# Attention and routed FFN on one core: group sums left in PSUM, epsilon, power and minus-mean on GpSimd, x1 of row tile 3 before the choice

**Profiler page.** How to read it: one execution, slowest core, us unless ns; L and a number is a source line. 1 busy time by engine, 2 the same in 40 slices (tenths; PEclk the granted TensorE clock), 3 DMA queues, 4 the chain that set the end, 5 groups by cost and what they waited for, 6 DMA issues and landing times.

```text
span 290.4 us, 3997 instructions
## 1 busy us (share of the span) xinstructions
PE 276.2 (95%) x1340; PEld 219.9 (76%) x1340; DVE 197.5 (68%) x451; ACT 139.3 (48%) x252; POOL 71.3 (25%) x78
## 2 busy tenths in 40 slices
PE   8899897999999998999999999999999999999992
PEld 3666666678677777899988888888888888888871
DVE  3689999899899989787574553476754443443441
ACT  4664944936948078637843732432332332332300
POOL 3433293294361045312720000004100000000022
PEclk9999999999999999999999999999999999999999
DMA  6991865963791322400000000001200000000002
GB/s 206 380 373 58 301 242 196 347 254 112 257 349 55 135 87 61 144 1 20 8 4 0 2 0 0 0 0 72 74 1 0 0 0 0 0 0 0 2 34 111
DMA packets 14592, 28.23 MB, mean 97 GB/s; under 512 B 1320, under 2 KB 2088, under 8 KB 14576
## 3 DMA queue, kind: packets, MB, share of 16 engines
q1 hardware_dynamic: 13120, 24.02, 23.2%
q0 software_dynamic: 1456, 4.00, 4.5%
HBM read 21.59 MB, written 6.43 MB: 96 GB/s over the span
## 4 chain that ended last, share of the span: by engine, by line
PE 80%; DVE 12%; ACT 4%; issue 2%; POOL 0%; POOLq 0%; ACTq 0%
PE E L1058 12%; PE E L1059 12%; PE E L1060 12%; PE X L1058 8%; PE X L1059 7%; PE X L1060 7%; PE P L1059 5%; PE P L1060 5%; PE P L1058 5%; PE P L1128 2%; DVE bn L684 1%; PE P L1084 1%; DVE xrow L706 1%; DVE nmax L674 1%; DVE attT_lo L715 1%
## 5 line engine op out<-in xcount | busy, mean ns | idle before, releaser
L533 ACT ACTIVATE att<-E,b1c 128x512 f32<-128x512 f32 (+1 forms) x32 | 21.1, 660 | 53.3 <-PE E L1060 53.3
L469 ACT ACTIVATE w_hi<-w_raw 128x512 fp32r<-128x512 f32 (+1 forms) x40 | 25.1, 630 | 35.5 <-PE P L1060 35.1
L396 POOL DMA_INDIRECT out<-xrow,id_put x8 | 8.5, 1067 | 131.7 <-DVE xrow L955 130.3
L909 DVE TENSOR_TENSOR w_lo<-w_raw,w_hi 128x512 fp32r<-128x512 f32 x32 | 22.1, 690 | 14.1 <-ACT w_hi L469 14.1
L904 DVE TENSOR_TENSOR w_lo<-w_raw,w_hi 128x512 fp32r<-128x512 f32 x32 | 22.0, 687 | 6.7 <-ACT w_hi L466 6.1
L1058 PE MATMUL E<-xT_hi,w_hi 128*128 128x512 f32 x64 | 24.9, 389 | 0.0
L1059 PE MATMUL E<-xT_lo,w_hi 128*128 128x512 f32 x64 | 24.9, 389 | 0.0
L1060 PE MATMUL E<-xT_hi,w_lo 128*128 128x512 f32 x64 | 24.9, 389 | 0.0
L466 ACT ACTIVATE w_hi<-w_raw 128x512 fp32r<-128x512 f32 (+1 forms) x40 | 24.7, 622 | 0.0
L335 POOL TENSOR_TENSOR xT_lo<-xT_raw,xT_hi 128x512 fp32r<-128x512 f32 x16 | 20.4, 1291 | 14.2 <-ACT xT_hi L420 14.1
L1058 PE MATMUL E<-attT_hi,w_hi 128*128 128x384 f32 (+1 forms) x64 | 23.5, 366 | 0.0
(11 more groups left out here) (272 smaller groups left out, 712.2 us busy)
## 6 DMA issues: line engine op xcount, KB each, us to landing
xT_raw<-in_xT SPq DMA_DIRECT2D x4, 1024.0 KB, 7.1
xrow<-in_x SPq DMA_DIRECT2D x4, 1024.0 KB, 9.3
w_raw<-in_w1T SPq DMA_DIRECT2D x4, 1024.0 KB, 9.8
w_raw<-in_w2T SPq DMA_DIRECT2D x4, 1024.0 KB, 11.7
out<-xrow SPq DMA_DIRECT2D x16, 256.0 KB, 3.4
ctx_raw<-in_ctxT SPq DMA_DIRECT2D x2, 512.0 KB, 8.0
ctx_raw<-in_ctxT SPq DMA_DIRECT2D x2, 256.0 KB, 3.4
hot<-in_ctxT SPq DMA_DIRECT2D x1, 512.0 KB, 4.7
```

The lines of the kernel that those rows point to most:

```text
L396: pool.indirect_dma_start(out_rows[:, :], bass.IndirectOffsetOnAxis(ap=id_put[:, r:r + 1], axis=0), xg[:, r, :], None, bounds_check=N - 1, ...
L469: act.activation(w2_hi[:, slot], w2_raw[:, bass.ds(f, 1), :].rearrange("p a h -> p (a h)"), ACT.Copy).then_inc(done, 1)
L533: act.activation(g[:, slot, cols], h_ps[slot][:, cols], ACT.Gelu, bias=b1c[:, bass.ds(f, 1)]).then_inc(gelu_ok, 1)
L909: dve.tensor_tensor(w2_lo[:, slot], w2_raw[:, bass.ds(f, 1), :].rearrange("p a h -> p (a h)"), f32(w2_hi[:, slot]), ALU.subtract).then_inc ...
```

**Timings so far.**

| what | value |
|---|---|
| time, median of 3 | 292.76 us (292.67 to 292.87) |
| the profiled execution's own time | 292.13 us |
| its span in the profile | 290.4 us |
| TensorE matmul busy | 276.2 us (95%) |
| VectorE busy | 197.5 us (68%) |
| ScalarE busy | 139.3 us (48%) |
| GpSimd busy | 71.3 us (25%) |
| granted TensorE clock | 1.0 of full, the whole span |
| busy from 20 to 50 us | TensorE 26.9, VectorE 28.7, ScalarE 17.3, GpSimd 14.5 us |
| busy from 96 to 120 us | TensorE 22.1, VectorE 22.0, ScalarE 13.9, GpSimd 9.4 us |

**Task.**

```python
def ffn(hidden):                       # E = 8 experts, K = 2, CAP = 128, H = 512, F = 2048
    x = hidden.reshape(-1, 512)        # 2048 tokens
    probs = softmax(x @ router_w.T)
    top_p, top_i = top_k(probs, 2)
    expert = top_i.T.reshape(-1)       # all first choices, then all second choices
    pos = (running count of the token's expert) - 1
    keep = pos < CAP
    buf = zeros(E * CAP, 512).at[expert * CAP + pos].set(x[token], mode='drop')
    h = gelu(buf @ w1.T + b1) @ w2.T + b2
    return zeros_like(x).at[token].add(where(keep, h[dest], 0) * top_p)

def xattn(t, ctx):                     # per batch: t is 512 x 512, ctx 512 x 256
    q, k = ctx @ Wq.T + bq, ctx @ Wk.T + bk
    return t @ softmax(q @ k.T).T      # x_m = t attention^T

x = x + xattn(layernorm(x), ctx)       # x is 4 x 512 x 512, float32, eps = 1e-5
x = x + ffn(layernorm(x))
```

**Patch.** The grouped sums of the logits are written to columns 16 to 31 of each 128 of the same PSUM bank instead of the SBUF tile `lg2`, and `logits_max` reads them there; it runs right behind `take_l`, and the semaphore that frees the bank (`g4_ok`) is now raised after the logits are put together. Adding epsilon, the power and minus the mean times the scale are four dependent instructions of GpSimd (`scales`), each waiting for the one before; VectorE's instructions for them and the semaphores between are gone. `x1` of row tile 3 stands between `logits_max` and `choice`, no longer behind both. Declarations are left out below.

```diff
...
+        lg_ps = L_ps[:, :].rearrange("p (t g) -> p t g", t=LT)[:, :, 2 * E:4 * E]
         pos_ps = Pb[0][:, 0:2 * E * NT]
...
-            def power(out_ap, in_ap, done):
-                pool.tensor_tensor(out_ap, in_ap, half_neg[:, 0:in_ap.shape[1]], ALU.pow).then_inc(done, 1)
+            pchain = Chain(pool, pool_chain)
+            def scales(stats, rs_ap, nm_ap, done):
+                pchain(pool.tensor_scalar(nm_ap, stats[:, :, 1], EPS, None, ALU.add))
+                pchain(pool.tensor_tensor(rs_ap, nm_ap, half_neg[:, 0:nm_ap.shape[1]], ALU.pow))
+                pchain(pool.tensor_tensor(nm_ap, stats[:, :, 0], rs_ap, ALU.mult))
+                pool.tensor_scalar(nm_ap, nm_ap, -1.0, None, ALU.mult).then_inc(done, 1)
...
                 pool.wait_ge(var_ok, nb + 1)
-                power(rstd[:, LT * nb:LT * nb + LT], var_eps[:, :], rstd_ok)
+                if nb >= 1:
+                    pool.wait_ge(xadj_ok, LT * nb)
+                scales(mv, rstd[:, LT * nb:LT * nb + LT], nmr[:, :], nmr_ok)
                 lo_xT(nb, LT - 1)
...
                     pool.wait_ge(varf_ok, 1)
-                    power(rsf[:, 0:1], vef[:, 0:1], rsf_ok)
+                    scales(mvf[:, 0:1], rsf[:, 0:1], nmf[:, 0:1], nmf_ok)
...
                 pool.wait_ge(varf_ok, r + 1)
-                power(rsf[:, r:r + 1], vef[:, r:r + 1], rsf_ok)
+                scales(mvf[:, r:r + 1], rsf[:, r:r + 1], nmf[:, r:r + 1], nmf_ok)
             for r in range(TB, RT):
...
                 pool.wait_ge(varf_ok, rows_step(r) + 1)
-                power(rsf[:, r:r + 2], vef[:, r:r + 2], rsf_ok)
+                scales(mvf[:, r:r + 2], rsf[:, r:r + 2], nmf[:, r:r + 2], nmf_ok)
             pool.wait_ge(table_out, 16)
...
                 chain(ins)
+                if b >= 1:
+                    dve.wait_ge(nmr_ok, b)
                 for t in range(LT):
                     ins = dve.bn_aggr(mv[:, t, :], bn[:, t, :])
-                chain(ins)
-                dve.tensor_scalar(var_eps[:, :], mv[:, :, 1], EPS, None, ALU.add).then_inc(var_ok, 1)
-            def mean_x(b):
-                dve.wait_ge(rstd_ok, b + 1)
-                if b >= 1:
-                    dve.wait_ge(xadj_ok, LT * b)
-                dve.scalar_tensor_tensor(out=nmr[:, :], in0=mv[:, :, 0], scalar=-1.0, in1=rstd[:, LT * b:LT * b + LT],
-                                         op0=ALU.mult, op1=ALU.mult).then_inc(nmr_ok, 1)
+                ins.then_inc(var_ok, 1)
...
                 dve.wait_ge(g4_done, b + 1)
-                dve.tensor_reduce(lg2[:, b % 2], by_group(L_ps, 2 * E), AX.X, ALU.add).then_inc(g4_ok, 1)
+                chain(dve.tensor_reduce(lg_ps, by_group(L_ps, 2 * E), AX.X, ALU.add))
...
                 tiles = slice(LT * b, LT * b + LT)
+                dve.wait_ge(nmr_ok, b + 1)
+                chain(dve.tensor_tensor(lgt[:, :, :], lg_ps[:, :, 0:E],
+                                        rstd[:, tiles].unsqueeze(2).to_broadcast([P, LT, E]), ALU.mult))
+                dve.tensor_tensor(raw[:, tiles, :], lgt[:, :, :], lg_ps[:, :, E:2 * E], ALU.add).then_inc(g4_ok, 1)
                 dve.wait_ge(g4_ok, b + 1)
-                chain(dve.tensor_tensor(lgt[:, :, :], lg2[:, b % 2, :, 0:E],
-                                        rstd[:, tiles].unsqueeze(2).to_broadcast([P, LT, E]), ALU.mult))
-                chain(dve.tensor_tensor(raw[:, tiles, :], lgt[:, :, :], lg2[:, b % 2, :, E:2 * E], ALU.add))
                 for t in range(LT * b, LT * b + LT):
...
                     ins = dve.bn_aggr(mvf[:, r, :], bnf[:, r, :])
-                chain(ins)
-                dve.tensor_scalar(vef[:, rs[0]:rs[-1] + 1], mvf[:, rs[0]:rs[-1] + 1, 1], EPS, None, ALU.add).then_inc(varf_ok, 1)
-            def mean_rows(rs):
-                dve.wait_ge(rsf_ok, rows_step(rs[0]) + 1)
-                rr = slice(rs[0], rs[-1] + 1)
-                dve.scalar_tensor_tensor(out=nmf[:, rr], in0=mvf[:, rr, 0], scalar=-1.0, in1=rsf[:, rr],
-                                         op0=ALU.mult, op1=ALU.mult).then_inc(nmf_ok, 1)
+                ins.then_inc(varf_ok, 1)
...
                 softmax_norm(nb, 1)
-                if nb == 1:
-                    mean_x(0)
-                elif b >= 0:
+                if b >= 1:
                     x1(b, 0)
...
                     take_l(b)
-                    logits(b)
+                    logits_max(b)
                     x1(b, 3)
+                    choice(b)
                 if b == 0:
                     stats_rows([0])
-                if b == 1:
-                    mean_rows([0])
                 if nb >= 1 and not last:
                     split_qk(nb + 1, 0)
-                if nb:
-                    mean_x(nb)
                 if last:
...
                 dve.wait_ge(rtab_in, 16 * RT)
+                dve.wait_ge(nmf_ok, rows_step(RT - 1) + 1)
                 dve.tensor_tensor(pr[:, :, :], rtab[:, :, 0:E], rsf[:, :].unsqueeze(2).to_broadcast([P, RT, E]),
...
             stats_rows([2])
-            mean_rows([1])
             stats_rows([3])
-            mean_rows([2])
             early_g(2)
-            mean_rows([3])
             lo_w1(0, 0, 0)
...
                         stats_rows([r, r + 1])
-                    if not end and f == 1:
-                        mean_rows([r, r + 1])
                     if not end and f == 2:
                         stats_rows([r + 2, r + 3])
-                    if not end and f == 3:
-                        mean_rows([r + 2, r + 3])
                     if not end and f in (2, 4):
```

More of the change, by code:

```diff
@@ L125, in build @@
         mv = sb("mv", [P, LT, 2])
-        var_eps = sb("var_eps", [P, LT])
         rstd = sb("rstd", [P, NT])
@@ L132, in build @@
         grw = sb("grw", [P, HC, GW])
-        lg2 = sb("lg2", [P, 2, LT, 2 * E])
         lgt = sb("lgt", [P, LT, E])
@@ L161, in build @@
         mvf = sb("mvf", [P, RT, 2])
-        vef = sb("vef", [P, RT])
         rsf = sb("rsf", [P, RT])
@@ L225, in build @@
         attT_done, attT_hi_ok, attT_lo_ok = sem("attT_done"), sem("attT_hi_ok"), sem("attT_lo_ok")
-        var_ok, rstd_ok, nmr_ok, xadj_ok = sem("var_ok"), sem("rstd_ok"), sem("nmr_ok"), sem("xadj_ok")
+        var_ok, nmr_ok, xadj_ok, pool_chain = sem("var_ok"), sem("nmr_ok"), sem("xadj_ok"), sem("pool_chain")
         xm_done, x1_done = sem("xm_done"), sem("x1_done")
@@ L236, in build @@
         xg_in = [sem(f"xg_in{r}") for r in range(RT)]
-        varf_ok, rsf_ok, xn_ok, xgT_done, xgT_hi_ok, xgT_lo_ok = (sem("varf_ok"), sem("rsf_ok"), sem("xn_ok"), sem("xgT_done"),
+        varf_ok, xn_ok, xgT_done, xgT_hi_ok, xgT_lo_ok = (sem("varf_ok"), sem("xn_ok"), sem("xgT_done"),
                                                                  sem("xgT_hi_ok"), sem("xgT_lo_ok"))
```

**Predicted.** The prediction took TensorE, busy for 95% of the span, to bound the kernel. Removed waits gain 2.7 us and the later third row tile costs 1.1 us: 292.8 - 2.7 + 1.1 = 291.2 us, range 289.6 to 292.9 us.

**Outcome.** Change in run time: -1.3%.

The changed kernel took 288.97 us (median of 4 runs, 288.58 to 289.21) against 292.74 us before (292.67 to 292.87): the ratio is 0.987, 95% interval 0.9855 to 0.9886. Measured again, with five rounds on another occasion, it took 289.65 us (288.75 to 289.93) against 292.65 us, ratio 0.9891 (0.9862 to 0.9921). The gain is 3.8 us in the first measurement and 3.0 us in the second; the forecast was 1.6 us.

What follows compares the result with a forecast made beforehand.

Steps and rivals of the forecast that it cites:

- The direction and the place: Between 20 and 50 us: three TensorE waits behind VectorE, 3.1 us in all, shrink or vanish; chance of faster 0.77.
- The stretching of VectorE's small products, and that an operand in PSUM stops it: VectorE beside GpSimd's large subtraction: logits' product and sum swell from 0.19 to 1.31 and 1.25 us; PSUM operand stops it.
- The gain at the softmax rows: TensorE's 0.74 us wait for the softmax rows: 0.3 us gained, as GpSimd's next subtraction is pushed against the softmax scaling.
- The gain at x1 of row tile 3 and k_lo: TensorE's waits of 1.36 us for x1 of row tile 3 and 1.03 us for k_lo both vanish.
- What removes the 1.03 us before k_lo's product: TensorE's wait for k_lo: logits' sums in PSUM and x1 of row tile 3 ahead of the choice make it vanish.
- The share of the order of x1 and choice: VectorE's queue: x1 of row tile 3 ahead of the choice helps remove the waits of 1.36 and 1.03 us.
- The third gathered row tile 1.1 us later: Near 111 to 117 us: three successive GpSimd chains of some 1.7 us delay it 1.1 us (0.6 to 1.6), nothing absorbing it.

**Why the prediction was wrong.**

**The main cause.** The kernel is faster because VectorE's queue between 26 and 44 us is shorter and TensorE no longer waits for it. Small VectorE instructions, 0.15 to 0.2 us unhindered, had stretched to 1.0 to 1.4 us each there, to the end of GpSimd's streaming subtractions. Over that part of attention TensorE's own sequence, measured between the same two instructions, fell from 36.58 to 33.06 us: 3.52 us. With the group sums moved to PSUM as the only change it fell by 1.40 us, and the time from 292.65 to 291.22 us. With epsilon and minus-mean of the attention batches put back on VectorE in the changed kernel it grew by 1.92 us again, and the time from 289.65 to 291.30 us (that trace lost another 0.93 us later, at the row tiles). Moving those products is the larger part, the sums in PSUM the other: 1.40 + 1.92 = 3.32 of 3.52 us. Putting the sums alone back in SBUF cost 1.23 us of the same stretch.

**The direction and the place: right.** The prediction named three TensorE waits as what the change removes: 0.74 us for the softmax rows, 1.36 us for x1 of row tile 3 (the residual sum that frees a PSUM bank) and 1.03 us for k_lo (the low part of k). All three are gone.

**The stretching of VectorE's small products, and that an operand in PSUM stops it: right.** The product and the sum of the logits take 0.186 to 0.193 us in every batch after, 0.19 to 1.31 before. The Trainium skill, "SBUF — State Buffer", section "Who interferes with whom", says: "A DVE instruction with at most one SBUF input, outside the 2-port perf modes, does not contend with GpSimd". The trace agrees: in the changed kernel each of the two has one operand in SBUF and one in PSUM, and none stretched.

**The gain at the softmax rows, counted as 0.3 us: mis-sized.** It was 0.78 us. The prediction had taken 0.44 us off the wait of 0.74 us, as GpSimd's longer chain pushes its next subtraction against the softmax scaling. That collision took place, as one scaling took 1.09 us beside 0.49 us for the others:

```profile
28.10 1.29 POOL L334 TENSOR_TENSOR xT_lo<-xT_raw,xT_hi 128x512 fp32r<-128x512 f32 x1
...
28.58 1.09 DVE L686 TENSOR_SCALAR att<-att,rZ 128x512 f32<-128x512 f32 x1
...
29.78 0.49 DVE L686 TENSOR_SCALAR att<-att,rZ 128x512 f32<-128x512 f32 x1
```

But VectorE no longer had the 1.17 us of minus-mean there, so even the delayed rows, ready at 30.27 us, held no product of TensorE back: it began at 30.45 us, 0.53 us behind the group of transpositions ahead of it, where it had begun 1.34 us behind that group before. A collision behind a larger gain costs only what exceeds the slack.

**The gain at x1 of row tile 3 and k_lo, counted as 2.4 us: a little too small.** It was 2.74 us. The forecast had added up the waits in brackets before the matmuls, and such a wait is counted only from the modelled end of the matmul ahead. The weight loads of the same three instructions had waited 0.98, 1.79 and 1.27 us, 4.0 us in all, and the true gain, 3.52 us, lay between the two sums. These are the weight loads in the kernel before:

```profile
31.55 0.16 PEld L1084 LDWEIGHTS P<-att,rcw 128*32 128x32 f32 x8 [0.98 <-DVE att L679]
...
44.51 0.42 PEld L1098 LDWEIGHTS X<-ident,att 128*128 128x128 f32 x4 [1.79 <-DVE xrow L706]
47.51 0.19 PEld L1058 LDWEIGHTS E<-k_hi,q_hi 128*128 128x128 f32 x1 [1.27 <-DVE k_lo L669]
```

**What removes the 1.03 us before k_lo's product: wrong.** The prediction let it vanish with the sums in PSUM and x1 of row tile 3 ahead of the choice of experts. With the sums in PSUM as the only change it stayed at 1.03 us. With both, and only epsilon and minus-mean of the attention batches on VectorE, it was 1.01 us. The prediction had left out the addition of epsilon, which stood stretched in the same queue of VectorE and leaves it with the change; this is it in the kernel before:

```profile
35.74 1.43 DVE L692 TENSOR_SCALAR var_eps<-mv 128x4 f32<-128x4 f32 x1
```

With these products on VectorE, minus-mean also waited 0.52 us for GpSimd's power just ahead of k_lo. The sums are needed too: with them alone back in SBUF the wait was 1.18 us.

**The share of the order of x1 and choice: wrong.** The prediction gave the order a part in removing the waits. With the choice put first again in the changed kernel it took 289.70 us, against 289.65 us. With the old order and the sums in PSUM as the only change, the wait of 1.36 us for x1 had vanished too. Once the logits were short, VectorE stood idle for 1.12 us ahead of that x1, until TensorE's last product for it was done.

**The third gathered row tile 1.1 us later: mis-sized, the largest single error.** It was 0.28 us. The prediction gave each GpSimd chain (epsilon, power and two products) 1.7 us, and the three ran one after another, in 1.5 to 1.8 us each: that part was right. Its 1.1 us does not follow from it, as ScalarE could not take the third tile at once before either. In the kernel before, minus-mean of that tile was done at 113.92 us, and ScalarE, busy without a gap, began to normalise the tile 1.8 us later:

```profile
113.76 0.16 DVE L761 SCALAR_TENSOR_TENSOR nmf<-mvf,rsf 128x1 f32<-128x1 f32 x1
...
115.70 0.83 ACT L456 ACTIVATE att<-xrow,nmf,rsf 128x512 f32<-128x512 f32 x1
```

Three chains of 1.7 us from 110.95 us on, an estimate of where the first could have begun, end at 116.05 us: 0.35 us late, by the prediction's own figure. Counted from TensorE's first product of batch 2's attention energies (at 47.51 us before, 43.66 us after), minus-mean of the third tile came 2.0 us later in the changed kernel (68.45 against 66.41 us), and ScalarE's queue hid all but 0.3 us of it. With these products back on VectorE the stretch shrank by 0.38 us and the time by 0.26 us.

**The sum.** Forecast: 2.7 us gained, 1.1 us lost. Shown: 3.5 us gained, 0.3 us lost, so 3.2 us below the kernel before, or 289.5 us. The gain was counted 0.8 us too small and the loss 0.8 us too large, and both errors point the same way. The repeated measurement gave 289.65 us, just inside the range's lower end of 289.6; the first gave 288.97 us. That one of the two fell inside is luck: two errors of 0.8 us stood in the forecast either way. What differed between the two profiled runs of the same kernel was the start: TensorE's first energies product began at 10.60 us in one and at 11.81 us in the other, after a later landing of the context. What decides that landing was not tried and stays open.

**What to carry to other kernels.**

Look for VectorE instructions on small tiles whose longest duration is several times their shortest: where the long ones end with a streaming GpSimd instruction, put one operand in PSUM or move the small work to GpSimd, behind the streaming instruction. Then size the gain from the weight loads' waits as well as the matmuls', and charge a new collision or a longer chain only for what goes beyond the slack behind it: here ScalarE's queue hid all but 0.3 us of a delay of 2.0 us. Differences under 1 us of this kernel are judged from the same TensorE instructions in two traces, past the first loads.

**What the runs showed of the hardware that was not expected.**

- VectorE's products and sums with two inputs in SBUF on 128x32 took 0.19 us alone and 0.78 to 1.31 us when they began beside a GpSimd subtraction of 128x512, ending within 0.1 us of its end; a VectorE tensor_scalar from SBUF to SBUF on 128x4 went from 0.17 to 1.43 us. With one operand in PSUM the products and sums stayed at 0.19 us.
- It goes the other way too: GpSimd's instructions on 128x1, the power aside, took 0.19 to 0.25 us alone and up to 0.89 us beside VectorE's subtractions from SBUF. In one trace TensorE reached the third row tile 0.93 us later than in the changed kernel for that.
- GpSimd's additions and products of 128x1 and 128x4 took 0.19 to 0.25 us alone, far less than its power: 0.56 us for one column, 1.03 us for four.
- The first loads of the same program landed up to 1.2 us apart between executions.
